# Graph attention on one core: GpSimd's penalty and mask addition, each in two instructions of two tiles

### Which function is being tuned?

```python
h = jnp.maximum(_layernorm(x, axis=-1), 0.0)
# _L0_gnn_ref(h, adj, ...), with h as its x:
h = (x @ W.T).reshape(n, H, D)
s_src = jnp.einsum('nhd,hd->nh', h, a_src)
s_dst = jnp.einsum('nhd,hd->nh', h, a_dst)
attn = s_src[:, None, :] + s_dst[None, :, :]
attn = attn + adj_matrix[:, :, None] * We[:, 0] + be
mask = (adj_matrix > 0)[:, :, None]
attn = jnp.where(mask, attn, -jnp.inf)
attn = jax.nn.leaky_relu(attn, ALPHA)
attn = jax.nn.softmax(attn, axis=1)
h_out = jnp.einsum('ijh,jhd->ihd', attn, h).reshape(n, H * D)
return h_out + x @ Wr.T + br
# and the layer returns x + that
```

### What was edited?

The penalty and the mask addition of four column tiles (128 x 2048 elements) are each made in two instructions of 128 x 1024 elements, over row tiles 0 and 1, then 2 and 3. The semaphores `pen_ready` and `masked` rise by 2 twice, where they rose by 4 once.

```diff
                 gp.wait_ge(adj_here[s], t * 2 + (16 - 8 * s))
                 if not (isinstance(t, int) and t == 0):
                     gp.wait_ge(masked, t)
-                gp.tensor_scalar(pen[:, :, :], raw[:, s], 0.0, -BIG, ALU.is_le, ALU.mult).then_inc(pen_ready, 4)
+                for n in range(0, 4, 2):
+                    gp.tensor_scalar(pen[:, n:n + 2, :], raw[:, s, n:n + 2, :], 0.0, -BIG, ALU.is_le, ALU.mult)\
+                      .then_inc(pen_ready, 2)
 
             def mask(t, s):
-                gp.wait_ge(pen_ready, t + 4)
-                gp.tensor_tensor(raw[:, s], raw[:, s], pen[:, :, :], ALU.add).then_inc(masked, 4)
+                for n in range(0, 4, 2):
+                    gp.wait_ge(pen_ready, t + (n + 2))
+                    gp.tensor_tensor(raw[:, s, n:n + 2, :], raw[:, s, n:n + 2, :], pen[:, n:n + 2, :],
+                                     ALU.add).then_inc(masked, 2)
```

### What does the profiler show before the change?

How to read it: one execution, slowest core, us unless ns; L and a number is a source line. 1 busy time by engine, 2 the same in 40 slices (tenths; PEclk the granted TensorE clock), 3 DMA queues, 4 the chain that set the end, 5 groups by cost and what they waited for, 6 DMA issues and landing times. The chain is left out here.

```text
span 5784.8 us, 167373 instructions
## 1 busy us (share of the span) xinstructions
PE 5722.5 (99%) x60322; PEld 2176.9 (38%) x60322; DVE 5626.2 (97%) x8689; ACT 5414.9 (94%) x6408; POOL 5327.2 (92%) x1183
## 2 busy tenths in 40 slices
PE   7999999999999999999999999999999999999998
PEld 6433333333333333333333333333333333333333
DVE  5899999999999999999999999999999999999998
ACT  4799999999999999999999999999999999999998
POOL 4699999999999999999999999999999999999997
PEclk9999999999999999999999999999999999999999
DMA  5322222222222222222222222222222222222221
GB/s 175 90 72 80 78 79 78 77 78 79 85 71 79 79 76 85 73 84 78 72 85 77 79 78 77 78 79 78 77 86 71 77 85 72 84 78 72 85 76 59
DMA packets 337353, 465.72 MB, mean 81 GB/s; under 512 B 30849, under 2 KB 204033, under 8 KB 337153
## 3 DMA queue, kind: packets, MB, share of 16 engines
q1 hardware_dynamic: 337152, 463.03, 27.1%
HBM read 436.22 MB, written 26.74 MB: 80 GB/s over the span
## 5 line engine op out<-in xcount | busy, mean ns | idle before, releaser
L896 DVE SCALAR_TENSOR_TENSOR ps<-bank,table,work 128x512 f32<-128x512 f32 x8192 | 5501.2, 743 | 51.7 <-PE bank L1147 15.2
L607 ACT ACTIVATE ps<-ps,shift 128x1024 f32<-128x1024 f32 x4096 | 4426.7, 1144 | 245.7 <-DVE ps L896 245.4
L483 POOL TENSOR_TENSOR work<-ps 128x2048 f32<-128x2048 f32 (+1 forms) x512 | 2356.7, 4603 | 299.0 <-ACT ps L607 271.6
L1164 PE MATMUL bank<-ps,table 128*32 128x512 f32 x16384 | 2172.8, 595 | 0.0
L1147 PE MATMUL bank<-drow,sel 128*32 128x512 bf16 x24580 | 1993.7, 380 | 10.4 <-DVE ps L896 7.2
L435 POOL TENSOR_SCALAR pen<-raw 128x2048 bf16<-128x2048 f32 x257 | 1820.6, 7084 | 25.2 <-issue 3.6
L1147 PEld LDWEIGHTS bank<-drow,sel 128*32 128x32 bf16 x24580 | 691.5, 97 | 1961.0 <-DVE ps L896 1204.1
L1169 PE MATMUL bank<-ps,unit_col 128*8 128x512 f32 x8320 | 1144.5, 592 | 0.2 <-PEq L1301 0.2
L439 POOL TENSOR_TENSOR raw<-raw,pen 128x2048 f32<-128x2048 f32 x257 | 1060.4, 4126 | 0.0
L1153 PE MATMUL bank<-drow,sel 128*128 128x512 bf16 x2047 | 788.4, 385 | 1.8 <-ACT work L600 1.7
L1164 PEld LDWEIGHTS bank<-ps,table 128*32 128x32 f32 x16384 | 474.3, 109 | 411.1 <-issue 173.0
(11 more groups left out here) (120 smaller groups left out, 591.0 us busy)
## 6 DMA issues: line engine op xcount, KB each, us to landing
raw<-in_adj_dram SPq DMA_DIRECT2D x257, 1024.0 KB, 5.3
table<-table_dram SPq DMA_DIRECT2D x512, 272.0 KB
ps<-in_x_dram SPq DMA_DIRECT2D x8, 1024.0 KB, 12.2
table_dram<-resid SPq DMA_DIRECT2D x64, 128.0 KB, 1.7
resid_dram<-result SPq DMA_DIRECT2D x64, 128.0 KB, 1.8
sel<-col_dram SPq DMA_DIRECT2D x512, 12.0 KB
resid<-resid_dram SPq DMA_DIRECT2D x16, 512.0 KB, 5.4
out_dram<-result SPq DMA_DIRECT2D x16, 512.0 KB, 4.3
```

The source lines that it names most:

```text
L483: gp.tensor_tensor(dsum[:, s % 2, lo - 4:hi - 4, :], ps[:, lo:hi, 2 * v, :], ps[:, lo:hi, 2 * v + 1, :], ALU.add).then_inc(paired, 2)
L607: nc.scalar.activation(two, two, ACT.Exp, bias=shift[:, h:h + 1], scale=scales[h]).then_inc(p_ready, 1)
L896: v.scalar_tensor_tensor(ps[:, PLACE[h], 2 * v_half + at % 2, :], V[at % 4][:, :], table[:, at // 2, at % 2, C + h:C + h + 1], tbl[:, at % ...
L1164: return mm(NUM[m // G][g:g + D, :], table[:, at, j, h * D:(h + 1) * D], ps[:, m, 2 * v + j, :], start=fresh, stop=False, skip_group_check ...
```

### What were the times without the change?

| what | value |
|---|---|
| time, median of 3 runs | 5786.08 us (5786.01 to 5787.0) |
| the profiled execution's own time | 5786.59 us |
| its span | 5784.8 us |
| TensorE matmul, busy | 5722.5 us, 99% |
| VectorE, busy | 5626.2 us, 97% |
| ScalarE, busy | 5414.9 us, 94% |
| GpSimd, busy | 5327.2 us, 92%, 1183 instructions |
| busy from 3000 to 4000 us | PE 999.45, DVE 992.49, ACT 954.94, POOL 945.90 us |
| busy from 1000 to 5000 us, mean of 1000 us | PE 999.24, DVE 991.75, ACT 955.50, POOL 945.76 us |
| groups of four tiles masked from 1000 to 5000 us | 184 |
| granted TensorE clock | 0.996 of full |

### What was predicted before the run?

The prediction took TensorE and VectorE together to bound the steady stretch, with 94 us more GpSimd work swallowed by idle time and nothing released earlier; only the ramp added: 5786.1 + 0.4 = 5786.5 us, range 5781 to 5794.

### What happened to the run time?

The kernel needs nearly the same time, 0.15% less.

The kernel after the change takes 5777.93 us, the median of 22 runs (5776.26 to 5779.66); the kernel before took 5786.31 us in its 22 (5785.28 to 5787.89). The ratio is 0.9985, 95% interval 0.9979 to 0.9991: 8.4 us or 0.15% faster. The profiled execution took 5777.16 us with a span of 5775.4 us; that of before 5786.59 us with a span of 5784.8 us.

What follows compares the result with a forecast made beforehand.

Steps and rivals of the forecast that it cites:

- The steady loop: 1000 to 5000 us: TensorE and VectorE bind together, none waits for GpSimd; its idle swallows 0.37 us per group of four.
- What an added instruction costs: On GpSimd, an estimated 183 ns fixed each: 0.37 us per group of four column tiles, 94 us busy over 256 groups.
- Nothing starts earlier: TensorE waits for the full count of four as before, and no mask addition can start earlier; no work is removed.
- The path that sets the end: End of the kernel: only the ramp lies on this path; 5786.1 + 0.4 = 5786.5 us.
- the ramp: Stretch ahead of the loop: the only added time that reaches the end, well below 1 us, entered as +0.4 us.
- The strongest rival that I named: Loop: fixed part near 0.6 us per added instruction, GpSimd sets the pace, about 5812 us; chance of slower 0.09.

### Why was the prediction wrong?

**What caused the gain.** The change gains 8.4 us in the first 175 us of the kernel, and nothing in the loop. There, in the stage that projects `x`, GpSimd makes the first two penalties (one pass over 128 x 2048 entries of `adj`, 7.1 us each) between its residual additions (a constant row onto `x`). A whole penalty holds up some of VectorE's small instructions within SBUF: a `tensor_scalar` over 8 elements per partition took 4.94 us for its usual 0.17 and ended 0.03 us after the penalty. VectorE works in order, so TensorE idled 4.56 us behind it and then ran its matmuls at the clock of 1.2 GHz. With the penalty in two instructions of 1024 elements the same VectorE instruction, at the same 2.23 us after the penalty's start, took 0.17 us. This is shown by runs: with the split in the projection stage alone the kernel took 5777.2 us, with the split in the loop alone 5786.7 us (5786.5 before), and with nothing split but the two penalties issued later, where no such VectorE instruction meets them, 5777.9 us. With only one of the two moved clear and the other on top of such an instruction, it took 5784.4 us. How the first stall divides into hold and slower clock is read from the traces; no run has the one without the other.

**The steady loop: right.** I said that TensorE and VectorE set the pace together, that no engine waits for GpSimd, and that more GpSimd work would disappear in its idle time. GpSimd's waits for ScalarE went from 177.6 to 71.3 us in 4000 us, and the kernel that has the split in the loop alone takes 5786.7 us, as before.

**What an added instruction costs: right in kind, some 20% too high.** I took 183 ns fixed for each, 94 us in all. The penalty shows 2 x 3628 - 7084 = 172 ns. The mask addition shows 34.8 us of busy time over 257 added instructions, 135 ns, since its two halves overlap a little in the record (by their durations, 2 x 2154 - 4126, it is 182 ns); GpSimd is busy 77 us more. None of it reached the time.

**Nothing starts earlier: right.** TensorE waits for all four parts as before, and VectorE makes 5882 scores between 1000 and 5000 us in both kernels.

**The path that sets the end: the step that failed.** I wrote that only the ramp (what runs ahead of the loop) was left on that path, "well below 1 us", and put +0.4 us into the sum. That sized the ramp by GpSimd's own added time, and read "no engine waits for GpSimd" from the waits between 1000 and 5000 us, where nothing of the ramp stands. A held VectorE instruction isn't a wait in that list at all: it counts as busy. It shows as a duration, a maximum of 4940 ns beside a median of 172, and the rows read before the prediction had no VectorE durations of the projection stage. The term of the ramp measured -8.7 us: 6.48 us for the first penalty, of which 3.78 are the hold and 2.70 appear while TensorE's clock is down, and 2.46 us for the second, less a start 0.25 us later. The kernel as a whole gained 8.4 us.

**The strongest rival that I named** was a GpSimd that becomes the bottleneck in the loop. It was looked for on the slower side only; a cost inside the old kernel that a shorter instruction takes away was not among the cases.

**A rule beside the rows.** The Trainium skill, page "SBUF — State Buffer", section "SBUF: two separate sides", states that VectorE and GpSimd share a pair of SBUF ports under an exclusive lock that is kept for the whole instruction, against VectorE instructions in a two-port mode or with two SBUF inputs. The traces agree for GpSimd instructions of 2048 and 1536 elements: the `tensor_scalar` took 4.94, 5.24 and 3.23 us, each to within 0.03 us of the GpSimd instruction's end (whether it runs in a two-port mode, no row shows). They differ for 1024 elements, where VectorE's instruction took 0.17 us in the midst of one of 3.6 us, and for VectorE's `scalar_tensor_tensor` over two SBUF tensors, let go after 2.55 us, with 2.6 us of the 7.08 us penalty still to run. The Trainium skill, page "TensorE: Matmul & The Clock Gate", section "What's actually happening", states that the array's clock is 1.2 GHz when idle and 2.4 GHz when busy; the trace agrees, with 0.50 granted from 84 to 88 us, right after the idle time, and 1.00 from 92 us.

**What stays open.** Why the penalty's instructions of 1024 elements let VectorE through at once isn't known; the runs only show it at 1024 and the hold at 1536 and 2048. Size alone does not decide it: a GpSimd residual addition of 256 elements held a `scalar_tensor_tensor` to its end (0.69 us for 0.17), and in the penalty's part of 512 elements a cast took 0.69 us for its usual 0.29. Nor is it known why the `scalar_tensor_tensor` was let go in mid-instruction, 4.51 us into the penalty of 2048 elements and 4.09 us into the one of 1536. Whether a mask addition can hold VectorE was not tried.

### What carries over to other kernels?

Look at the stages ahead of the steady loop by themselves, and at durations there, not only waits: an instruction whose maximum is nearly 30 times its median is a stall that no list of waits names. Where GpSimd runs for several microseconds beside VectorE, place it beside VectorE instructions that it doesn't hold (here the scores, 739 to 753 ns from 1000 to 5000 us, the batch statistics and the copies from PSUM), or cut it, and time both; moving it gained as much as the split here. A hold of a few microseconds costs more than itself when TensorE idles behind it and its clock falls: 6.5 us for 3.8 us here.

### What was unexpected of the hardware?

- A VectorE instruction of 0.17 us can last as long as a GpSimd instruction: 4.94 and 5.24 us beside one of 2048 elements, 3.23 us beside one of 1536, and 0.17 us beside one of 1024 that takes 3.6 us.
- Which VectorE instructions are held depends on the instruction and on what it reads. Whole penalties held a `tensor_scalar`, a `scalar_tensor_tensor` and a cast (1.28 us for 0.29), all within SBUF. During the same penalties a PSUM copy of 0.17 us, residual additions from PSUM and one SBUF tensor of 0.41 us and a cast from PSUM of 0.41 us ran at their usual time, and so did, within SBUF, a reciprocal of 0.19 us and eight variance aggregations, 0.62 us together.
- Short GpSimd instructions hold as well: the `scalar_tensor_tensor` over 8 elements takes 0.69 us, not 0.17, where it meets a residual addition of 0.73 us on GpSimd. At 96.44 us of the kernel before it ended at 97.13 us, and that addition at 97.10.
